# Message gathers of a relational graph network: a bound on the row index, and places that point beyond it

**Trace summary.** The page is one execution under the profiler, slowest core; times in us unless marked ns, Lnnn a source line. Parts: engine busy times, 40 slices in busy tenths (PEclk is TensorE's granted clock), DMA queues, the critical chain, the costliest instruction groups (busy, mean ns, idle before and its releaser), DMA issues. The chain is left out here.

```text
span 2528.9 us, 45851 instructions
## 1 busy us (share of the span) xinstructions
PE 2287.2 (90%) x14080; PEld 1796.5 (71%) x14081; DVE 1414.9 (56%) x2060; ACT 680.0 (27%) x1007; POOL 700.7 (28%) x686
## 2 busy tenths in 40 slices
PE   6989895788779659699999999999999997999999
PEld 4756642677666325388888888888888884555878
DVE  8899898999737572234444444444444432433322
ACT  4277500455421041112322232222223210000210
POOL 0000000000028677304444444411111115776000
PEclk9999997899979879899999999999999998999999
DMA  3000010211131247235556556655655538887022
GB/s 115 2 1 0 24 42 22 74 62 62 60 87 43 115 146 311 95 130 175 187 193 218 190 183 207 211 192 182 218 197 187 192 138 305 301 293 273 1 67 78
DMA packets 135155, 352.66 MB, mean 139 GB/s; under 512 B 26765, under 2 KB 50370, under 8 KB 134968
## 3 DMA queue, kind: packets, MB, share of 16 engines
q1 hardware_dynamic: 78344, 171.17, 19.6%
q0 software_dynamic: 37168, 127.24, 15.5%
q10 hardware_dynamic: 19584, 53.49, 5.5%
HBM read 257.02 MB, written 94.81 MB: 139 GB/s over the span
## 5 line engine op out<-in xcount | busy, mean ns | idle before, releaser
L1523 PE MATMUL PS<-whi,ghi 128*128 (+1 forms) x1752 | 463.1, 345 | 0.0
L1523 PE MATMUL PS<-whi,glo 128*128 (+1 forms) x1752 | 451.4, 339 | 0.0
L1523 PE MATMUL PS<-wlo,ghi 128*128 (+1 forms) x1752 | 448.7, 337 | 0.0
L170 POOL DMA_INDIRECT slot_of<-slot_table,slot_at x176 | 196.6, 1117 | 796.0 <-DMA slot_table<-region_x 734.9
L1372 POOL DMA_INDIRECT region_h<-h_dram,rtab x137 | 151.7, 1107 | 615.0 <-PE PS L1509 607.3
L1407 ACT CAST ghi<-PS 128x768 fp32r<-128x768 f32 x147 | 117.7, 801 | 746.1 <-issue 363.3
L1523 PEld LDWEIGHTS PS<-wlo,ghi 128*128 128x128 f32 x1752 | 268.1, 188 | 39.7
L1523 PEld LDWEIGHTS PS<-whi,glo 128*128 128x128 f32 x1752 | 267.2, 188 | 38.3
L1523 PEld LDWEIGHTS PS<-whi,ghi 128*128 128x128 f32 x1752 | 268.3, 189 | 32.7
L1453 DVE TENSOR_TENSOR glo<-PS,ghi 128x768 fp32r<-128x768 f32 x147 | 140.8, 958 | 254.5 <-ACT ghi L1407 254.5
L1466 DVE COPY region_h<-PS 128x768 f32<-128x768 f32 x136 | 130.0, 956 | 238.2 <-PE PS L1523 234.7
(11 more groups left out here) (279 smaller groups left out, 2997.5 us busy)
## 6 DMA issues: line engine op xcount, KB each, us to landing
wraw<-in_L_gnn_W_rel_dram SPq DMA_DIRECT2D x34, 2304.0 KB
msg_dram<-region_h ACTq DMA_DIRECT2D x136, 384.0 KB
msg_dram<-CT SPq DMA_DIRECT2D x54, 384.0 KB
region_h<-uv_rows SPq DMA_DIRECT2D x10, 640.0 KB, 3.8
ct_dram<-CT SPq DMA_DIRECT2D x1, 6400.0 KB, 20.9
region_h<-ct_dram SPq DMA_DIRECT2D x10, 640.0 KB, 4.8
region_h<-m_rows SPq DMA_DIRECT2D x9, 640.0 KB, 5.5
region_p<-m_rows SPq DMA_DIRECT2D x8, 640.0 KB, 6.6
```

The lines of the kernel that those rows point to most:

```text
L170: pool.indirect_dma_start(result[:, t:t + 1], None, table, bass.IndirectOffsetOnAxis(index[:, t:t + 1], 0)).then_inc(done[c % 2], 16)
L1523: last = nc.tensor.matmul(banks(2 + 2 * u, DIM)[:, a:a + w], g[:, u, k, :], w_[:, slot, k, a:a + w].rearrange("p o n -> p (o n)"), start=( ...
```

**Old kernel.**

| what | us |
|---|---|
| median time, 3 runs | 2533.58 |
| the profiled execution's own time | 2530.72 |
| its span | 2528.9 |
| busy: PE | 2287.2 (90%) |
| busy: PEld | 1796.5 (71%) |
| busy: DVE | 1414.9 (56%) |
| busy: ACT | 680.0 (27%) |
| busy: POOL | 700.7 (28%) |
| data moved by DMA | 352.66 MB, mean 139 GB/s |
| granted TensorE clock, mean | 0.961 of full speed |

**Reference program.**

```python
def layer0(x):                       # two graph-attention layers, 8 heads of 128, then 1 of 768
    h = relu(layernorm(x))
    return x + gat2(relu(gat1(h)))
def layer1(x, src, dst, edge_type):  # 1250 nodes, 20000 edges (sorted by dst), 34 relations, 768 wide
    h = relu(layernorm(x))
    seg = edge_type * n + dst
    agg = segment_sum(h[src], seg, 34 * n)
    cnt = segment_sum(ones, seg, 34 * n)
    mean = agg.reshape(34, n, 768) / maximum(cnt, 1).reshape(34, n, 1)
    h1 = einsum('rni,rio->no', mean, W_rel) + h @ W_root + b_rgcn
    xw = h1 @ W_gcn
    deg = segment_sum(ones, dst, n) + 1
    dinv = rsqrt(deg)
    out = segment_sum(xw[src] * (dinv[src] * dinv[dst])[:, None], dst, n)
    return x + out + xw * (dinv * dinv)[:, None] + b_gcn
```

**Modification.** Lookups for padding places now read the last entry of `slot_table` in place of entry 0. Entries of `slot_table` for pairs that do not occur get 1048576 (`ABSENT`) added, which is beyond the rows of `msg_dram`. The message gather carries `bounds_check`, so that a row number beyond the bound is not fetched and its place in `mg` is not written. VectorE clears the whole ring `mg` before the stage, and the release of the ring for the first gathers moves from TensorE to this clearing.

```diff
--- before.py
+++ after.py
@@ -44,6 +44,7 @@
 
 F_SRC, F_DLOC, F_REL, F_DREL, FIELDS = 0, 1, 2, 3, 4
 TABLE_COLS = -(-REL_TILES // P)
+ABSENT = 1 << 20
 CC = NP + RELATIONS
 
 
@@ -536,7 +537,8 @@
                     link(v.scalar_tensor_tensor(etab[:, :, F_REL], real[:, :], -1.0, si[:, 0, :], ALU.add, ALU.add))
                     link(v.scalar_tensor_tensor(sflat_f[:, :], etab[:, :, F_SRC], float(RELATIONS), etab[:, :, F_REL],
                                                 ALU.mult, ALU.add))
-                    v.tensor_tensor(slot_at[:, :], sflat_f[:, :], real[:, :], ALU.mult)
+                    link(v.scalar_tensor_tensor(sflat_f[:, :], sflat_f[:, :], -float(NP * RELATIONS - 1), real[:, :], ALU.add, ALU.mult))
+                    v.tensor_scalar(slot_at[:, :], sflat_f[:, :], float(NP * RELATIONS - 1), None, ALU.add)
                     link(v.scalar_tensor_tensor(etab[:, :, F_DREL], etab[:, :, F_DLOC], float(RELATIONS), etab[:, :, F_REL],
                                                 ALU.mult, ALU.add))
                     drel = etab[:, :, F_DREL].rearrange("p (g q) -> p g q", q=GT)
@@ -1071,7 +1073,8 @@
                     v.tensor_copy(pair_place[:, :, :], pairi[:, 1, :, :])
                     link(v.scalar_tensor_tensor(slots[:, :, :], rbase.unsqueeze(1).to_broadcast([P, NT, RELATIONS]),
                                                 float(P), slots[:, :, :], ALU.mult, ALU.add))
-                    v.tensor_copy(pairi[:, 0, :, :], slots[:, :, :]).then_inc(s_tables, 1)
+                    link(v.tensor_scalar(in_tile[:, :, :], present[:, :, :], -float(ABSENT), float(ABSENT), ALU.mult, ALU.add))
+                    v.tensor_tensor(pairi[:, 0, :, :], slots[:, :, :], in_tile[:, :, :], ALU.add).then_inc(s_tables, 1)
 
                     for n in range(TABLE_COLS):
                         last = v.tensor_scalar(started[:, n, :], rbase, float(-n * P), pidx[:, :], ALU.add, ALU.is_le)
@@ -1587,7 +1590,8 @@
                                 t = n * RING + u
                                 pool.wait_ge(s_us, t + 1)
                                 pool.indirect_dma_start(mg[:, u, :], None, msg_dram,
-                                                        bass.IndirectOffsetOnAxis(slot_of[:, t:t + 1], 0)).then_inc(s_mg[u], 16)
+                                                        bass.IndirectOffsetOnAxis(slot_of[:, t:t + 1], 0),
+                                                        bounds_check=REL_TILES * P - 1, oob_is_err=False).then_inc(s_mg[u], 16)
 
                 @block.scalar
                 def _(act):
@@ -1617,6 +1621,7 @@
                                     with dve.If(i > 0):
                                         add(i * 2, i * RING + RING, i * 2 + 1, 1)
                             add(i * 2 + 1, i * RING + (RING + GT), i * 2 + 2, 0)
+                    v.memset(mg[:, :, :].rearrange("p u c -> p (u c)"), 0.0).then_inc(s_us, RING)
                     groups = pairs(dve)
                     with dve.Fori(0, GROUPS_MIN // 4) as i:
                         sums(i)
@@ -1628,7 +1633,6 @@
 
                 @block.tensor
                 def _(pe):
-                    pe.sem_inc(s_us, RING)
                     pe.sem_inc(s_ad, 2)
                     groups = pairs(pe)
                     with pe.Fori(0, GROUPS // 2) as i:
```

**Predicted.** TensorE was taken to set the gather stage's pace; the first gather's wait and the tables summed to about plus 5 us, and an even chance of GpSimd becoming the limit raised it to 2540 us, range 2534 to 2555.

**After the run.** Change in run time: +0.30%.

The changed kernel takes 2541.01 us (median of 8 runs, 2539.27 to 2543.92), the kernel before 2533.44 us in its 8 runs (2532.06 to 2534.99). The ratio is 1.0030 with a 95% interval of 1.0019 to 1.0041: 7.6 us or 0.3% slower.

What follows compares the result with a forecast made beforehand.

Steps and rivals of the forecast that it cites:

- main step: At the last gather stage's start, the first gather waits for the clearing, moving from 2099.7 to about 2105 us.
- plain sum: First matmul's delay, 3 to 5.5 us, plus tables and slot addresses, 0.5 to 1 us: about plus 5 us.
- The clearing: VectorE before the first gather: clearing 128x6144 elements estimated at 5.6 us, eight times the 698 ns for 128x768.
- Issued later it meets less of the loads: First gather's way to TensorE: issued later, it meets fewer weight and count loads; first matmul moves 3 to 5.5 us.
- The tables: One more VectorE instruction each, at 0.5 us; the pair table may hide: 0.5 to 1 us together.
- The bound: Message gathers: checking adding over 0.05 us each makes GpSimd the limit, 0.1 us costs some 9 us; even chance.
- 11% of rows left out: Last gather stage: 2528 of 22528 rows left out relieve DMA engines but take nothing from the chain ending the stage.

**Why the prediction was right, and where its terms were off.**

The forecast of 2540 us (2534 to 2555), slower, held: 2541.01 us. Its main step was that the cost lies in the first gather waiting for a clearing of the whole ring, ahead of a stage in which TensorE is the limit. This is what the runs show: with that clearing added, TensorE's first product came 13.35 us after the entry into the stage in place of 7.02. With the clearing alone put into the old kernel it took 2539.81 us, a ratio of 1.0022 (1.0013 to 1.0032); with the clearing alone taken out of the changed kernel it took 2534.36 us, 0.9998 (0.9989 to 1.0007) of before. Cut into eight clears with a release each, the same clearing left 2534.44 us (1.0004, 0.9994 to 1.0013).

That 2540 came within 1 us is partly luck. The plain sum stood at 5 us, or 2538.6; the rest was put on for an even chance that the bounded gathers would become the limit. No such loss of several us came, and two terms that the sum had too low or left out, the first product and the clock, filled its place.

Point by point:

- The clearing was put at 5.6 us, as eight times a clearing of 128x768 elements; it took 5.18 us. The two durations (698 ns for 768 elements a partition, 5178 ns for 6144) are 0.83 ns per element apart. The Trainium skill, "VectorE: DVE Perf Modes", section "Zero memsets can be issued as uint32 (trn2)", says that a memset takes one cycle per element whatever the type. The two durations agree that the time goes with the elements; the elements here have 4 bytes already.
- "Issued later it meets less of the loads, so the first matmul moves by 3 to 5.5 us": this was the term that failed. The first matmul moved by 6.3 us from the stage's entry (7.02 to 13.35 us), more than the clearing itself. The first gather started 5.9 us later (0.16 to 6.05 us after the entry), since it began only 0.87 us after the end of the clearing, and it was no faster on its way. It needed 6.86 us from its start to TensorE before and 7.30 us after; with the clearing alone in the old kernel 7.52 us. The later start let the weights go ahead (their first use by ScalarE came 7.0 us after the entry in place of 10.8), but not the loads as a whole. While the first gather was under way, SyncE's queue still moved 1.70 MB, against 1.98 MB before, and took more of the DMA engines' time (packets, MB, share of the 16 engines; before, then after):

```profile
q1 hardware_dynamic: 646, 1.98, 76.5%
q1 hardware_dynamic: 2561, 1.70, 84.0%
```

- The clock was not in the sum. After the wait TensorE restarted at 1.2 GHz, and in the changed kernel's trace it stayed there some 3 us longer than before, worth about 1.5 us at half speed. The wait's length does not set this: with the clearing alone the clock was back within 3.2 us, and without any clearing it took 5.9 us. The Trainium skill, "TensorE: Matmul & The Clock Gate", section "Part 1: The HAM clock gate", calls the point at which the clock rises variable from run to run. The traces here differ too, from 3.0 to 6.2 us, but with one trace for each kernel none shows how far one kernel varies.
- The tables were put at 0.5 to 1 us. The VectorE stage that fills the slot addresses ended 0.2 us later (its successor's first instruction at 131.36 against 131.16), and the stretch of VectorE that makes the pair table took 3.88 us in place of 3.33. No cost in the kernel's time can be told from zero: with tables, bound and rows left out, but no clearing, it was 0.9998 of before. The 3.6 us by which the changed kernel's trace reached the gather stage later are not theirs: 3.1 us of them stand in the trace with the clearing alone and 2.9 us in the one with the bound alone, both with the old tables, and 1.0 us in the one with the new tables and no clearing.
- The bound was given an even chance to cost over 0.05 us a gather, with GpSimd as the limit from there. It cost just that, 53 ns (945 to 998 at the median), and took a gather's turn from 1.25 to 1.30 us. The forecast set this against 1.30 us of TensorE for a tile, an average that includes the start at half clock; at full clock it is 1.29 us (a group of four every 5.16 us). So the gathers did become the slower side, yet no loss of several us came, because the difference is some 0.01 us a tile and the ring has a lead to spend: eight tiles of 1.29 us are 10.3 us, a gather and its landing 1.0 and 4.5 us. From the start of a group's last gather to the group's addition, the lead sank from 9.8 to 6.5 us over the changed kernel's stage. Before, it stood at 10.3 us, and after a delay of GpSimd that cost 1.4 us of it the faster gathers had won that back within ten groups; in the changed kernel they did not. With the bound alone and every row read, the profile lists 0.9 us of waits of TensorE late in the stage, and the kernel took 2536.35 us (1.0010, 1.0001 to 1.0020).
- That the 11% of rows left out would buy nothing on the chain was right against the kernel before: late in the stage the DMA share fell from 0.84 to 0.70 while TensorE, busy for all of 48 us before, was busy for 47.68. Against a bound without rows left out they probably buy some 2 us (2534.36 against 2536.35 us, neither with a clearing), which the forecast did not look at.

The main cause of the 7.6 us is therefore the single release behind the clearing of the ring (5.9 us of it with the clearing alone). The remainder, 1.7 us, lies inside the intervals of the runs and was not assigned; the one trace of the changed kernel has 1.5 us of clock and 0.7 us of late waits that the one with the clearing alone has not.

**What to carry to other kernels.**

Before traffic is cut, look whether the engine that waits for it waits at all: here 14.8 us once, at the start, and that wait is the one which the preparation of the cut made longer. A buffer that has to be prepared before its first use is released piece by piece, so that the first transfer waits for its own piece and the rest hides behind the transfers. A producer only slightly slower than its consumer costs little as long as the ring's lead outlasts the stage, but it no longer wins back a delay; count the lead before fearing, or trusting, the rate.

**What the runs showed of the hardware that was not expected.**

An indirect gather of 128 rows holds GpSimd for 945 to 947 ns at the median without a bound and for 998 to 1002 ns with one, whether 11% of the rows lie beyond it or none does. So the places left out save DMA traffic but no time on GpSimd. They do not save packets either: the changed kernel's DMA moved as many as before (135157 against 135155), 1262 more of them under 512 B.

The first bounded gather started 0.87 us after the clearing that released it, the first unbounded one 0.27 us after it. Part of this the trace shows: with the bound a register move stands before each gather, the first at 2108.4 us in the changed kernel, right behind the end of the clearing at 2108.32; there is none without it. What fills the time up to 2109.19 was not looked into.

```profile
L1592 POOLq MOVE  x176: 29/29/37, 2108.4 to 2338.3; - x176
```

After an idle of 15 to 21 us TensorE's granted clock stayed at 0.50 for 3.0 to 6.2 us of dense products, in no relation to the length of the idle: about 3 us in the two traces without the bound, 5.7 to 6.2 us in the four with it. Whether the bound has a part in that or only the moment at which the products began was not told apart.
